# Low half of the last attention's transposed rows moved from VectorE to GpSimd, fewer warming products, and new instruction lists, in an eight-core graph network

**Trace summary.** How to read it: one execution, slowest core, us unless ns; L and a number is a source line. 1 busy time by engine, 2 the same in 40 slices (tenths; PEclk the granted TensorE clock), 3 DMA queues, 4 the chain that set the end, 5 groups by cost and what they waited for, 6 DMA issues and landing times.

```text
span 228.4 us, 5901 instructions; the slowest of 8 cores (226.6 to 228.4 us)
## 1 busy us (share of the span) xinstructions
PE 217.5 (95%) x2048; PEld 206.6 (90%) x2048; DVE 181.3 (79%) x700; ACT 172.1 (75%) x438; POOL 125.7 (55%) x123
## 2 busy tenths in 40 slices
PE   7899999999999899999999999999999989999990
PEld 6798999899999899999999999899899879998980
DVE  2669899997787542882495579999999999989995
ACT  2558999999999889468668855997896998454630
POOL 2237767889784767525338811471625163768712
PEclk9999999999999999999999999999999999999997
DMA  4761842402121002010000500010000000000014
GB/s 116 230 139 50 180 146 82 123 10 68 49 70 46 3 9 87 0 50 0 0 3 0 114 26 3 3 46 3 0 3 1 3 1 3 1 3 0 0 49 138
DMA packets 10686, 10.61 MB, mean 46 GB/s; under 512 B 801, under 2 KB 10529, under 8 KB 10530
## 3 DMA queue, kind: packets, MB, share of 16 engines
q1 hardware_dynamic: 10658, 10.24, 16.5%
HBM read 9.19 MB, written 1.05 MB: 45 GB/s over the span
## 4 chain that ended last, share of the span: by engine, by line
PE 43%; ACT 28%; DVE 20%; issue 5%; DMA 2%; POOL 1%; DVEq 0%; SPq 0%; POOLq 0%
PE bank L842 20%; ACT e L1104 9%; PE bank L991 8%; PE bank L1021 4%; ACT p L1109 3%; PE bank L932 3%; DVE p L1168 2%; DVE stats L1211 2%; DVE bank L1172 2%; PE bank L892 2%; DVE xn L1266 2%; PE bank L1007 2%; ACT w_w L1057 2%; DVE xn L1237 2%; DVE xT L1168 2%
## 5 line engine op out<-in xcount | busy, mean ns | idle before, releaser
L1172 DVE CUSTOM_DVE_ANT_0 bank<-bank,bias 128x128 f32<-128x128 f32 x152 | 39.0, 320 | 13.4 <-PE bank L1007 11.6
L1104 ACT ACTIVATE e<-bank,neg_max 128x128 f32<-128x128 f32 x128 | 37.3, 421 | 4.4 <-DVE neg_max L1172 4.4
L785 POOL TENSOR_TENSOR rstd<-var_eps,minus_half 128x2 f32<-128x2 f32 (+1 forms) x26 | 17.9, 688 | 40.2 <-DVE var_eps L1218 39.4
L842 PE MATMUL bank<-xT,w_w 128*128 128x256 f32 x240 | 35.7, 288 | 0.1
L842 PEld LDWEIGHTS bank<-xT,w_w 128*128 128x128 f32 x240 | 30.8, 189 | 0.6 <-ACT xT L1072 0.3
L804 POOL TENSOR_TENSOR x<-x,rows_all 128x512 f32<-128x512 f32 x16 | 20.8, 1303 | 16.3 <-PE bank L932 16.2
L842 PE MATMUL bank<-w_o,xT 128*128 128x256 f32 x192 | 29.5, 290 | 0.0
L991 PE MATMUL bank<-w_w,hT 128*128 128x256 f32 x192 | 28.6, 288 | 0.0
L842 PEld LDWEIGHTS bank<-w_o,xT 128*128 128x128 f32 x192 | 24.9, 189 | 0.3 <-issue 0.2
L842 PE MATMUL bank<-xT,w_q 128*128 128x256 f32 x144 | 25.0, 292 | 0.2 <-DVE xn L1168 0.2
L991 PEld LDWEIGHTS bank<-w_w,hT 128*128 128x128 f32 x192 | 24.5, 189 | 0.2
(11 more groups left out here) (98 smaller groups left out, 540.1 us busy)
## 6 DMA issues: line engine op xcount, KB each, us to landing
stage<-in_L_gnn_w SPq DMA_DIRECT2D x8, 256.0 KB, 3.2
rows_all<-in_rows SPq DMA_DIRECT2D x1, 1280.0 KB, 10.5
x<-in_x SPq DMA_DIRECT2D x3, 256.0 KB, 6.0
out<-x SPq DMA_DIRECT2D x3, 256.0 KB, 2.7
adj<-in_adj SPq DMA_DIRECT2D x4, 128.0 KB, 5.6
stage<-in_L_gnn_WcT SPq DMA_DIRECT2D x2, 256.0 KB, 2.8
stage<-in_L_gnn_Wo SPq DMA_DIRECT2D x2, 256.0 KB, 2.7
x<-in_x SPq DMA_DIRECT2D x2, 128.0 KB, 3.0
```

The source lines that it names most:

```text
L785: nc.gpsimd.tensor_tensor(rstd[s][:, g], var_eps[s][:, g], minus_half[:, g], ALU.pow).then_inc(rstd_ready.sem, 1)
L842: last = mm(dst, *pair, start=n == m == c == 0, stop=n == len(PAIRS) - 1 and c == C - 1, skip_group_check=True)
L1104: last = activation(e[:, item(s, l, i) % E_RING, g, :], by_block(u)[:, g], ACT.Exp, scale=-1.0, bias=neg_max[turn(s, l)][:, b, n:n + 1])
L1172: return V.tensor_tensor_reduce(out=scores, in0=scores, in1=mask, op0=ALU.add, op1=ALU.min, scale=-scale, scalar=least, accum_out=neg)
```

**Starting point.**

| | us |
|---|---|
| median of 3 runs (229.47 to 229.81) | 229.78 |
| the profiled execution's own time | 230.39 |
| its span, first to last instruction, slowest core (4) | 228.4 |
| spans of the 8 cores | 226.6 to 228.4 |
| TensorE busy, with warming products | 217.5 (95%) |
| VectorE busy | 181.3 (79%) |
| ScalarE busy | 172.1 (75%) |
| GpSimd busy | 125.7 (55%) |

**Task.**

```python
def reference(x, adj, ...):
    x = _L0_gnn_ref(x, adj, adj, ...)   # layernorm, 8-head masked attention, MLP 256-1024-256 with gelu
    x = _L1_gnn_ref(x, adj, ...)        # twice: one-head masked attention, width 128, then layernorm
    x = _L2_gnn_ref(x, adj, ...)        # 8-head masked attention, then layernorm
    x = _L3_gnn_ref(x, adj, ...)        # one-head masked attention, width 256, then layernorm
    return x

def _L3_gnn_ref(x, adj, Wq, Wk, Wv, Wo, bo, gamma, beta):
    Q = x @ Wq
    K = x @ Wk
    V = x @ Wv
    sc = jnp.einsum('bld,bmd->blm', Q, K) * scale          # scale = 1 / sqrt(256)
    sc = jnp.where(adj == 0, -jnp.inf, sc)
    w = jax.nn.softmax(sc, axis=-1)
    out = jnp.einsum('blm,bmd->bld', w, V)
    return layer_norm(x + out @ Wo + bo, gamma, beta)
```

**Change tried.** Layer 4 joins the layers whose low half is made by GpSimd (`T_rest`). ScalarE's full copy now releases the PSUM bank, and GpSimd subtracts the high part from that copy in SBUF. All streams share one full copy (`xT_full`), so the copy of a stream now waits for GpSimd's subtraction of the stream before. `S1` waits for the bank's release, which the full copy signals. `WARMED` rises from 7000 to 9500. The lists of all five engines are new throughout; below, of layer 4's part, VectorE's and GpSimd's last lines.

```diff
 DIRECT = {(0, "0")}
+RESTED = (*FULL, 4)
-WARMED, FILLER_WARM = 7000, 260
+WARMED, FILLER_WARM = 9500, 260
@@ ORDER, SP: first entries
-        "load.0.0 load.0.0.1 w_load.1.0 load_cols.0.0 w_load.0.0 load.1.0 load_adj.0.0 load.2.0 w_load.2.0 load_rows.0.0 w_load.3.0 "
+        "load.0.0.1 load.0.0 load_cols.0.0 w_load.0.0 w_load.1.0 load.1.0 load_adj.0.0 load.2.0 w_load.3.0 w_load.2.0 load_adj.2.0 "
@@ ORDER, PE: first entries
-        "T.0.0 q.0.0 k.0.0 k2.0.0 q2.0.0 T.1.0 S.0.0 S.0.0.1 S.0.0.2 S.0.0.3 T.2.0 fold.0.0 v.0.0 v2.0.0 k.1.0 q.1.0 k2.1.0 P.0.0 q2.1.0 "
+        "T.0.0 k.0.0 q.0.0 k2.0.0 q2.0.0 T.1.0 S.0.0 S.0.0.1 S.0.0.2 S.0.0.3 T.2.0 fold.0.0 k.1.0 v.0.0 v2.0.0 q.1.0 P.0.0 v.1.0 P.0.0.1 "
@@ ORDER, DVE: last entries
-        "o_add.2.3 T_lo.1.4 stats.2.3 mask1.0.4 T_lo.3.3a apply.2.3 o_add.3.3 p_inv.0.4 stats.3.3 mask1.1.4 apply.3.3 o_add.0.4 T_lo.2.4 "
-        "p_inv.1.4 stats.0.4 centre.0.4 centre.0.4.1 o_add.1.4 mask1.2.4 stats.1.4 T_lo.3.4 rescale.0.4 centre.1.4.1 centre.1.4 rescale.0.4.1 "
-        "p_inv.2.4 rescale.1.4 rescale.1.4.1 o_add.2.4 mask1.3.4 stats.2.4 p_inv.3.4 centre.2.4.1 centre.2.4 rescale.2.4.1 rescale.2.4 "
-        "o_add.3.4 o_add.3.4.1 stats.3.4 stats.3.4.1 centre.3.4 centre.3.4.1 rescale.3.4 rescale.3.4.1",
+        "mask1.0.4 apply.2.3 T_lo.3.3a o_add.3.3 stats.3.3 mask1.1.4 apply.3.3 p_inv.0.4 o_add.0.4 p_inv.1.4 stats.0.4 o_add.1.4 mask1.2.4 "
+        "centre.0.4 centre.0.4.1 rescale.0.4 rescale.0.4.1 p_inv.2.4 stats.1.4 centre.1.4 o_add.2.4 stats.2.4 centre.1.4.1 mask1.3.4 "
+        "centre.2.4 centre.2.4.1 rescale.1.4.1 p_inv.3.4 rescale.2.4 rescale.2.4.1 rescale.1.4 o_add.3.4 o_add.3.4.1 stats.3.4 stats.3.4.1 "
+        "centre.3.4.1 centre.3.4 rescale.3.4.1 rescale.3.4",
@@ ORDER, POOL: last entries
-        "norm.1.3 v_low.2.3 affine.0.3 v_low.3.3 norm.2.3 rstd.1.3 affine.1.3 add_row.0.4 norm.3.3 add_row.1.4 rstd.2.3 affine.2.3 rstd.3.3 "
-        "affine.3.3 rstd.0.4 add_row.2.4 add_row.3.4 rstd.1.4 rstd.2.4 rstd.3.4 rstd.3.4.1",
+        "add_row.1.3 affine.0.3 v_low.3.3 T_rest.0.4 norm.2.3 rstd.1.3 affine.1.3 add_row.0.4 add_row.1.4 norm.3.3 T_rest.1.4 rstd.2.3 "
+        "affine.2.3 rstd.3.3 T_rest.2.4 affine.3.3 add_row.2.4 rstd.0.4 T_rest.3.4 add_row.3.4 rstd.2.4 rstd.1.4 rstd.3.4 rstd.3.4.1",
@@ graph(), split()
         hi = op("T_hi", s, l, 0, t)
-        full = op("T_full", s, l, 0, t) if l == 4 else None
-        return hi, op("T_lo", s, l, 0, hi, full)
+        if l == 4:
+            return hi, op("T_rest", s, l, 0, op("T_full", s, l, 0, hi, ("T_rest", s - 1, l, 0) if s else None))
+        return hi, op("T_lo", s, l, 0, hi)
@@ build(), signals
-        hi_taken = signal("hi_taken", "T_hi T_full v_hi P_hi h_hi", only=lambda op: op[0] != "T_full" or op[2] == 4)
+        hi_taken = signal("hi_taken", "T_hi T_full v_hi P_hi h_hi", only=lambda op: op[0] != "T_full")
@@ GpSimd, T_rest
-                    if (s, l) in DIRECT:
+                    if (s, l) in DIRECT or l == 4:
                         pool.wait_ge(*emptied(("T", s, l, 0)))
-                    nc.gpsimd.tensor_tensor(xT[s][:, 1], full(s), xT[s][:, 0].bitcast(F32), ALU.subtract).then_inc(rest_ready.sem, 1)
+                    nc.gpsimd.tensor_tensor(xT[s][:, 1], xT_full if l == 4 else full(s), xT[s][:, 0].bitcast(F32), ALU.subtract).then_inc(rest_ready.sem, 1)
@@ TensorE, S1
                     if l == 4:
-                        pe.wait_ge(*hi_taken.at(("T_full", s, 4, 0)))
+                        pe.wait_ge(*emptied(("T", s, 4, 0)))
@@ ScalarE, T_full
-                        activation(xT_full, halves(u), ACT.Copy).then_inc(hi_taken.sem, 1)
+                        if s:
+                            act.wait_ge(*rest_ready.at(("T_rest", s - 1, l, 0)))
+                        taken_by(u, activation(xT_full, halves(u), ACT.Copy))
```

More of the change, by code:

```diff
@@ L227, in taker @@
         return ("w_lo", s, l, i)
-    if name == "T" and l in FULL:
+    if name == "T" and l in RESTED:
         return ("T_full", s, l, i)
@@ L696, in split_up @@
         def split_up(s, l):
-            return rest_ready.at(("T_rest", s, l, 0)) if l in FULL else emptied(("T", s, l, 0))
+            return rest_ready.at(("T_rest", s, l, 0)) if l in RESTED else emptied(("T", s, l, 0))
         def normal(s, l):
@@ L1241, in _ @@
                     dve.wait_ge(*hi_taken.at(("T_hi", s, l, 0)))
-                    low(u, ("T_full" if l == 4 else "T_hi", s, l, 0), xT[s][:, 1], xT[s][:, 0].bitcast(F32))
+                    low(u, ("T_hi", s, l, 0), xT[s][:, 1], xT[s][:, 0].bitcast(F32))
                 elif name == "v_rest":
```

**Outcome.** The edit cost 1.1% of the run time.

| | before | after |
|---|---|---|
| median, us | 229.63 (229.33 to 229.81) | 232.07 (231.61 to 232.77) |
| ratio to before, 95% interval | | 1.0106 (1.0085 to 1.0126) |
| span of the profiled execution, slowest core | 228.4 | 230.0 |
| spans of the 8 cores | 226.6 to 228.4 | 227.7 to 230.0 |
| VectorE busy | 181.3 | 180.0 |

The kernel became 1.06% slower, 2.4 us, where I had forecast 1.1 us less than the 229.78 us of before, and it lies outside my range. One execution was disturbed (255.81 us, at a lower granted clock) and is left out of the ratio and of the range above.

A forecast was written before the change was run, and what follows sets the result against it. Bounds: TensorE's own list in the opening, a ring through TensorE, VectorE and ScalarE in the last attention. Gains 0.8 + 0.6 + 0.2 = 1.6 us (228.2), cut to 1.1 us for waits: 228.7 us, 8 in 10 within 227.3 to 230.5.

The forecast's parts named there:

- VectorE is freed of 2.7 us, worth 0.6 us: Last attention: VectorE loses four subtractions of 0.68 us, bringing later masks and sums forward by part of one, 0.6 us.
- the other side's scenario: Low half 0.6 us later in four streams, VectorE's rescaling held up: 231.4 us; slower by over 0.2% was given 0.26.
- The longer way just fits: Last attention, last stream: GpSimd's low half ready at about 216.1 against 215.69 us, before TensorE's low product at 216.23.
- The opening gives back 0.8 us: Opening: five of twelve warming products ahead of the first real product leave, 1.07 us, of which 0.8 us counted.
- The new lists: 0.2 us gained, of uncertain sign: The new lists of the engines: a gain of 0.2 us, its sign called uncertain.

**Why the prediction was wrong.**

**The main cause.** The change makes the last attention end 1.77 us later, counted from the first scores product (212.46 against 210.69 us, median of eight cores); that is most of the measured 2.4 us. The largest part found is time in which VectorE was held up beside GpSimd's work on SBUF. With the low halves in GpSimd's list, its row additions fell on two of VectorE's centrings (the layernorm step that subtracts the mean; its two large operands lie in SBUF): they took 1.46 and 0.97 us, against about 0.5 us each before. With one row addition moved out of the way of the longer one, the changed kernel fell from 1.0106 to 1.0059 of before, about half of the loss, and its last attention ended 0.90 us earlier. Moving the low halves alone, in the old lists, cost 1.08% (1.0088 to 1.0128), the size of the whole change, and there two centrings and a rescaling together took 3.0 us more than usual, for a last attention that ended 3.1 us later. The rest of the 1.77 us goes with the later low half and with the second centring; that is read from the traces, and no run takes either away by itself.

**"VectorE is freed of 2.7 us, worth 0.6 us": half right, and given back.** VectorE does lose four subtractions of 0.68 us, and at the last transposes of the second eight-head attention the changed kernel is 0.7 us ahead, at those of the last attention still 0.36 us. With the subtractions put back on VectorE in the new lists all but 0.1 us of that first lead was gone and the kernel took 1.0154 of before, slower than the change itself (1.0106), so in those lists, and with the places that the subtractions were given, the relief is real. But from there on the lead is lost: a centring of two SBUF operands took 1.46 us where it takes 0.51 us undisturbed, since a GpSimd row addition of 1.28 us had started 0.10 us earlier. This is the item that I left out of the sum: only the other side's scenario has VectorE held up by GpSimd, at its rescaling and without an amount of its own. It cost 0.9 us on one instruction. The Trainium skill says in "SBUF — State Buffer", section "Who interferes with whom", that a VectorE instruction with two SBUF inputs contends with a GpSimd instruction that reads SBUF, and that the order in which they issue decides which one is blocked. The trace agrees, with 1.46 us against 0.51 us.

**"The longer way just fits": wrong.** I added 1.28 us to the end of ScalarE's full copy, found the low half 0.35 us later than before and still in time for TensorE's low product, and put the delay at nothing. I asked only when it would be needed and not what else GpSimd had to do then. For the last stream the full copy ended 0.37 us later than before, the low half 1.08 us later (201.31 against 200.23 us from the first scores; the subtraction itself took 1.50 us and not 1.28 us), and the low product started 0.06 us behind it, 0.85 us later than before; the last scores were 0.70 us later. For stream 2 the low half, 193.28 to 194.58, stands ahead of the affine of stream 3, which started 0.94 us later; in the new list a row addition stands ahead of the rstd of stream 0, which started 2.02 us later. In the old lists the same move made the affine 2.7 us later and the end 3.1 us later. I had priced a later low half at 0.6 us a stream as the slower case, 2.4 us in all; the loss came in near that size, from GpSimd's queue and the centring together.

**"The opening gives back 0.8 us": wrong.** I read twelve entries of the trace as twelve warming products. The program has six there, each with two entries, and the new setting leaves three of them, not seven of twelve. With four warming products taken out of the opening and nothing else changed the kernel measured 1.0006 (0.9992 to 1.002). What the opening waits for is GpSimd's first low half, which needs ScalarE's high and full copies, and not the first products: the first scores start 2.99 to 3.15 us behind the end of that low half on seven of eight cores, with six warming products as with three. The 2.56 us that I had read for them came from the slowest core of one execution, and were an exception: on another core of the same execution the twelve entries took 1.50 us. On the slowest core they ran ahead of the trace's first record of the granted clock, which stands at 10.63 us, at 0.21 us an entry; on the other the first record stands at 5.55 us, and they took 0.11 us each. The program as a whole has 32 warming products now against 30: five fewer in the opening, seven more in the last two attentions, where the model of the times sees more idle time of TensorE in the new lists.

**"The new lists: 0.2 us gained, of uncertain sign".** In the middle they gained nothing: stream 0's transposes for the second eight-head attention start at 110.8 us from the first scores, against 110.5 us before. Their worth can't be told apart from the low half, which they were made for: GpSimd's low half in the old lists cost 3.1 us at the end, in the new lists 1.77 us.

**What only looked like a cause.** In the changed kernel the last stream's scores are ready 1.2 us before VectorE masks them. With the mask put first it started 1.09 us earlier and the kernel was no faster (1.0118 against 1.0106): VectorE had the same work to do before the last sum, and two waits, of 0.37 and 0.59 us, were added.

**Open.** Some 0.6 us of the 2.4 us does not lie between the first scores and the end. The profiles with the new order of the first loads have the first scores at 14.3 to 14.8 us on average over the cores, those with the old order at 13.8 to 14.3, but with the one row addition moved, putting the old opening back changed the ratio only from 1.0059 to 1.0051, within the intervals. One thing was not followed up: with three warming products ahead of the first weight product the granted clock fell to 0.50, the 1.2 GHz level, in the opening on 6 of the 40 cores profiled, and on none of the 24 cores with six; on those 6 the first scores started 3.35 to 4.01 us behind the low half instead of 3.0 us. None of the 6 is in the changed kernel's own profile. Of the 0.9 us that is left in the last attention once that row addition is moved, the lateness of the last low half fits the amount (scores 0.75 us later than before), and so would in part the other long centring, which stays at 0.96 us; neither was taken away by itself.

**What to carry to other kernels.**

Before work is moved to an engine with idle time, write down what that engine does in the stretch where the work lands and what waits behind it; a busy share of 55% over the whole run said nothing of the stretch where the low halves landed, in which GpSimd then worked 6 us without a gap. For GpSimd also list which VectorE instructions with two SBUF operands would run beside it: one badly placed addition of 1.28 us cost 0.9 us of the end, and one swap in a list gave it back. And count products from the program, not from the trace's entries, and a wait on the slowest core against another core before pricing it.

**What the runs showed of the hardware.**

- The centring with two SBUF operands and a GpSimd addition that is under way: 1.46 us against 0.51 us, and it ends about 0.3 us after the addition. With the low halves moved alone, a rescaling, also with two SBUF operands, took 1.56 us against 0.48 us beside a subtraction of GpSimd. Such time is in no wait on a semaphore: the instruction itself is long, and the chain shows it as "issue". A VectorE sum of two instructions with one operand in PSUM and one in SBUF took 0.86 us beside a GpSimd addition, as without one.
- Twelve entries of warming products took 1.50 us on one core of the kernel before and 2.77 us on another. In all 64 cores of the eight profiles the entries in the opening followed one another by 0.21 us (median) ahead of the trace's first record of the granted clock, and by 0.11 us behind it; the record itself is of 1.00, the 2.4 GHz level, each time. That record came between 4.4 and 11.0 us. The share of 1.00 that a view gives for a stretch ahead of it stands for no record: there the entries ran as slowly as where 0.50 is recorded (0.21 us each, on one core of the run with fewer warming products).
- From the first scores product on, the median over the cores of each operation's time repeats to within 0.1 us between runs of the same lists; single cores of one run lie 0.2 to 0.8 us apart. The spread between cores, 226.6 to 228.4 us before, comes mostly from the opening, where the first scores start between 13.5 and 15.8 us.
